# Head blocks of eight strips in the second attention, with a split output projection and fused layer norms

## The diff under test

The first query half of the second attention goes in three blocks of eight strips for each key half, in place of one of 16 and one of 8, and its values are summed in tiles of 256 queries, so that the two banks `O` hold four blocks. The output projection of the second half adds three pairs of heads (`opart`) before the last pair (`oproj`), and stays in PSUM: the statistics and the residual addition read it there, and the copy and the normalising on ScalarE go. The layer norms' mean and variance come from `bn_aggr` on VectorE, the rest of the factors from GpSimd; the mean's share of the first sum is added later on ScalarE (`shift`). At the end, `centre` on VectorE subtracts the mean and a fused operation scales and adds. The subtractions of `wsplit` go from VectorE to GpSimd. `PULL` and `SLACK` have new values throughout, and so does the order on all engines.

```diff
-BLOCKS2 = [(0, 0, 0), (0, 0, 1), (0, 1, 0), (0, 1, 1), (1, 0, 0)]
+HEAD_BLOCKS = 3
+BLOCKS2 = [(0, b, g) for b in range(2) for g in range(HEAD_BLOCKS)] + [(1, 0, 0)]
 def parts2(a, g):
-    return 3 if a else (4, 2)[g]
+    return 3 if a else 2
 def strips2(a, g):
-    first, n = (0, 6) if a else ((0, 16), (4 * HT, 8))[g]
+    first, n = (0, 6) if a else (8 * g, 8)
 def between(c):
-    return ([("oproj", c)] + norm_of("proj", c) + [("x1", c), ("stats", "y", c), ("norm", "xn", c)]
-            + [("xnT", c)])
+    return (([("opart", c)] if c else []) + [("oproj", c), ("stats", "proj", c), ("x1", c), ("stats", "y", c),
+                                             ("ypow", c), ("norm", "xn", c), ("xnT", c)])
 def finish(c):
-    out = [("resid", c), ("fproj", c)] + norm_of("f", c) + [("add", c), ("store", c)]
+    out = [("resid", c), ("shift", c), ("fproj", c), ("stats", "f", c), ("centre", c), ("add", c), ("store", c)]
 PATH:
-    "wsplit": "AV",  "stats": "VG", "norm": "A", "oproj": "PA", "x1": "V", "add": "V",
+    "wsplit": "AG",  "stats": "VG", "norm": "A", "oproj": "P", "opart": "P", "ypow": "G", "shift": "A", "centre": "V", ...
-SLACK, RESERVED = 1.43, 1
+SLACK, RESERVED = 0.51, 1
+        def sums2(k):
+            return O[k % 2][:, QUARTER * (k // 2 % 2):QUARTER * (k // 2 % 2) + QUARTER]
 pv2:
-                    for h in range(4):
-                        u, c0, n = (h // 2, QUARTER * (h % 2), QUARTER) if g else (h, 0, HALF)
-                        last = add(h, n, HT * b + step, 4 * g + h, u, c0, *ends)
+                    for i in range(4):
+                        last = add(i, HT * b + step, 4 + i if g == 2 else 2 * g + i // 2, i // 2, QUARTER * (i % 2), *ends)
 opart, oproj on TensorE:
+                    pairs = range(PAIRS - 1) if k == "opart" else range(PAIRS - 1, PAIRS) if c else range(PAIRS)
                     for t in range(HT):
-                        for p in range(PAIRS):
+                        for p in pairs:
 stats on VectorE:
-                V.tensor_tensor(sums[:, ts, :], st[:, ts, 1:3], st[:, ts, 4:6], ALU.add)
-                V.tensor_tensor(diff[:, ts], st[:, ts, 1], st[:, ts, 4], ALU.subtract).then_inc(link, 1)
-                ch.wait()
...
+                for t in range(HT * c, HT * c + HT):
+                    last = V.bn_aggr(moments[:, int(n != "y"), t, :], st[:, t, :])
 x1 on VectorE:
-                    last = V.tensor_tensor(x1[:, ts, :], x1[:, ts, :], ya[:, ts, :], ALU.add)
+                    for t in range(HT):
+                        x, at = x1[:, HT * c + t, :], HT * c + t
+                        last = V.scalar_tensor_tensor(out=x, in0=m[:, t * P:(t + 1) * P], scalar=rstd[:, 1, at:at + 1],
+                                                      in1=x, op0=ALU.mult, op1=ALU.add)
 add on VectorE:
-                    last = V.tensor_tensor(x1[:, ts, :], x1[:, ts, :], ya[:, ts, :], ALU.add)
+                    for t in range(HT * c, HT * c + HT):
+                        last = V.scalar_tensor_tensor(out=x1[:, t, :], in0=ya[:, t, :], scalar=rstd[:, 1, t:t + 1],
+                                                      in1=x1[:, t, :], op0=ALU.mult, op1=ALU.add)
 wsplit on GpSimd in place of VectorE:
+                add(lo, w, hi.bitcast(F32), ALU.subtract).then_inc(lowered, 1)
```

More of the change, by code:

```diff
@@ L194, in finish @@
 def finish(c):
-    out = [("resid", c), ("fproj", c)] + norm_of("f", c) + [("add", c), ("store", c)]
+    out = [("resid", c), ("shift", c), ("fproj", c), ("stats", "f", c), ("centre", c), ("add", c), ("store", c)]
     if c:
         return out
-    return [("wts", g) for g in range(GROUPS)] + [("o2T", g, b) for g in range(GROUPS) for b in range(2)] + [("aoT",)] + out
+    return ([("wts", g) for g in range(HEAD_BLOCKS)] + [("o2T", g, b) for g in range(HEAD_BLOCKS) for b in range(2)]
+            + [("aoT",)] + out)
 PVS = [("pv1", n, j) for n in range(STEPS) for j in range(len(GROUPS1[half_of(n)]))] + [
@@ L262, in time_of @@
     if k == "pv2":
-        return 1.05 if not item[1] and not item[3] else 1.2 if item[1] else 0.6
+        return 1.2 if item[1] else 0.6
     if k == "o2T":
-        return {"P": (0.6, 0.3)[item[1]], "V": ((0.5, 0.35), (1.8, 1.3))[item[2]][item[1]]}[engine]
+        return {"P": 0.5, "V": (0.36, 1.5)[item[2]]}[engine]
     if k == "unit1":
@@ L276, in time_of @@
         return {"P": 0.25, "A": 0.62}[engine]
+    if k == "oproj" and item[1]:
+        return 0.95
     return TIME[k][path_of(item).index(engine)]
@@ L289, in needs @@
             "norm": [("stats", stats_for(item[1]), c)], "y0T": [("norm", "x", c)], "xnT": [("norm", "xn", c)],
-            "V": [("y0T", c)], "x1": [("norm", "proj", c)], "resid": [("stats", "y", c), ("x1", c)],
+            "V": [("y0T", c)], "x1": [("stats", "proj", c)], "resid": [("ypow", c), ("norm", "xn", c)],
             "fproj": [("oev", 1, 0, 0) if c else ("aoT",)],
-            "add": [("norm", "f", c)], "store": [("add", c)],
-            "oproj": [("scale", n) for n in range(PAIRS * c, PAIRS * c + PAIRS)], "v2p": [("xnT", c)]}[k]
+            "add": [("stats", "f", c), ("shift", c), ("centre", c)], "store": [("add", c)],
+            "oproj": [("opart", c), ("scale", STEPS - 1)] if c else [("scale", n) for n in range(PAIRS)],
+            "v2p": [("xnT", c)]}[k]
         out[first] += [last(i) for i in before]
+    if k == "opart":
+        out["P"] += [(("scale", n), "V") for n in range(PAIRS, STEPS - 1)]
+    if k == "ypow":
+        out["G"].append((("stats", "y", item[1]), "V"))
+    if k == "shift":
+        out["A"] += [(("resid", item[1]), "A"), (("stats", "proj", item[1]), "G")]
+    if k == "centre":
+        out["V"].append((("stats", "f", item[1]), "V"))
     if k == "fproj":
@@ L297, in needs @@
     if k == "aoT":
-        out["P"] += [(("o2T", g, 1), "V") for g in range(GROUPS)]
+        out["P"] += [(("o2T", g, 1), "V") for g in range(HEAD_BLOCKS)]
     if k == "V":
-        out["P"].append((WSPLITS[-1], "V"))
+        out["P"].append((WSPLITS[-1], "G"))
     if k == "wsplit" and item[1]:
@@ L532, in increments @@
         out["rope_done"] = 1
-    if k == "stats":
+    if k in ("stats", "ypow"):
         out["pow_done"] = 1
+    if k == "stats" and item[1] == "proj":
+        out["shift_known"] = 1
+    if k == "wsplit":
+        out["lowered"] = 1
     if k == "clear":
@@ L546 @@
 PULL = {
-    "V 1": 68.4, "V 2": 1.3, "V 3": -0.9, "V 4": 7.4, "V 5": 5.7, "V 6": 8.3, "V 7": 30.5, "add 0": 11.2,
-    "add 1": 24.7, "aoT": 61.1, "clear": 8.2, "consts": -1.1, "fproj 0": -8.0, "fproj 1": 12.4, "masks": 3.6,
[21 rows of a table removed]
+    "V 0": 2.1, "V 1": -17.6, "V 2": 75.8, "V 3": -36.1, "V 4": -3.2, "V 5": 27.7, "V 6": 0.8, "V 7": -14.5,
+    "add 1": -9.6, "aoT": 23.4, "centre 0": -6.0, "clear": -9.0, "fproj 0": -0.7, "fproj 1": -49.0, "masks": 25.2,
[24 rows of a table added]
 }
-SLACK, RESERVED = 1.43, 1
+SLACK, RESERVED = 0.51, 1
 def takes_bank(item):
-    return item[0] in PE_JOBS or item[0] in ("unit1", "unit2")
+    return owner(item) == item and (item[0] in PE_JOBS or item[0] in ("unit1", "unit2"))
 ORDER, BANK_AT, BEFORE_IN_BANK, EXPECTED = list_schedule()
 SEMS = ("s_ready", "exp_done", "sum_done", "pv_done", "m_ready", "evac_done", "vec_done", "rope_done", "link",
-        "pow_done", "added", "cleared")
-RAISED_BY = dict(zip(SEMS, "PAGPPAVGVGGG"))
+        "pow_done", "added", "cleared", "lowered", "shift_known")
+RAISED_BY = dict(zip(SEMS, "PAGPPAVGVGGGGG"))
 AFTER = {}
@@ L680, in routed_kernel @@
         nmr = sb("nmr", [P, 2, NT])
+        nmr_proj = sb("nmr_proj", [P, NT])
+        moments = sb("moments", [P, 2, NT, 2])
+        widened = sb("widened", [P, 2, NT])
+        less = sb("less", [P, 2, NT])
         live_wb = sb("live_wb", [P, EXPERTS, 2])
         st = sb("st", [P, NT, 6])
[L684 to L689, removed]
         rstd = sb("rstd", [P, 2, NT])
@@ L695, in routed_kernel @@
         sems = {n: semaphore(n) for n in SEMS}
-        s_ready, exp_done, sum_done, pv_done, m_ready, evac_done, vec_done, rope_done, link, pow_done, added, cleared = (
+        s_ready, exp_done, sum_done, pv_done, m_ready, evac_done, vec_done, rope_done, link, pow_done, added, cleared, lowered, shift_known = (
             sems[n] for n in SEMS)
@@ L720, in bank_of @@
         def bank_of(item):
-            return ring[BANK_AT[item]]
+            return ring[BANK_AT[owner(item)]]
         def keys(n, h, b):
@@ L961, in pv2 @@
                         ends = kb == 0, kb == NT - 1
[L962 to L964 removed]
+                        add(0, kb, 0, i, 0, *ends)
+                        add(1, kb, 1, 2, QUARTER * i, *ends)
+                        last = add(2, kb, 0, i, QUARTER, *ends)
                 else:
                     ends = step == 0, step == HT - 1
[L967 to L969 removed]
+                    for i in range(4):
+                        last = add(i, HT * b + step, 4 + i if g == 2 else 2 * g + i // 2, i // 2, QUARTER * (i % 2), *ends)
```

(120 more changed lines are left out.)

102 lines of the change are left out of this document (52 added, 50 removed), and 49 rows, old and new, of tables (PATH, PULL).

## What the kernel has to compute

```python
# x: [8, 1024, 128] float32; LN is a layer norm without weights, eps 1e-5
def block(x):
    y = LN(x)
    q, k, v = (heads(y @ W.T, 8, 64) for W in (Wq, Wk, Wv))
    q, k = rope(q), rope(k)
    a = softmax(causal(q @ k.T / 8)) @ v               # 8 heads of 64, causal
    x = x + LN(merge(a) @ Wo.T)
    z = LN(x)                                          # normalised once more inside, with norm_w and norm_b
    # four experts: quarter e of the tokens uses only the first m = 128 >> e features
    q, k, v = per_quarter(LN(z) * norm_w + norm_b, q_w, k_w, v_w, biases)
    o = merge(softmax(q @ k.T / sqrt(128)) @ v)        # 8 heads of 16, not causal
    f = per_quarter(o[..., :m] @ o_w[:m, :m].T + o_b[:m], zeros behind m) + z
    return x + LN(f)
```

## Baseline

| what | value |
|---|---|
| time, median of 3 | 325.44 us |
| the profiled execution's own time | 326.43 us |
| its span on the slowest core | 324.9 us |
| TensorE busy | 251.7 us (77%) |
| VectorE busy | 178.7 us (55%) |
| ScalarE busy | 128.1 us (39%) |
| GpSimd busy | 127.4 us (39%) |
| spans of the eight cores | 320.5 to 324.9 us |

### Its profile

One profiled execution on the slowest core, in us unless ns is written; L12 is line 12 of the kernel. 1 busy time (PEld: TensorE's weight loads), 2 busy tenths in 40 slices (PEclk: granted clock), 3 DMA queues, 4 the chain that ended last, 5 costly groups with the idle time before them and its releaser, 6 DMA issues.

```text
span 324.9 us, 5653 instructions; the slowest of 8 cores (320.5 to 324.9 us)
## 1 busy us (share of the span) xinstructions
PE 251.7 (77%) x1372; PEld 152.3 (47%) x1372; DVE 178.7 (55%) x355; ACT 128.1 (39%) x253; POOL 127.4 (39%) x162
## 2 busy tenths in 40 slices
PE   0167949989799989989859698998686638899930
PEld 0066838655565634744445244444553213454520
DVE  7355666577586873187857352558012229764142
ACT  0633412241233243243555343434258710467632
POOL 6212432885175467657941275781012000000011
PEclk9995987999799999999968989999689955699995
DMA  4923677547154041401541430100000122000011
GB/s 128 270 72 83 152 180 171 109 109 169 40 119 110 23 111 33 99 0 28 129 96 32 96 93 21 31 4 19 20 0 0 26 69 62 1 4 0 3 32 32
DMA packets 17680, 22.55 MB, mean 69 GB/s; under 512 B 4092, under 2 KB 9906, under 8 KB 17650
## 3 DMA queue, kind: packets, MB, share of 16 engines
q1 hardware_dynamic: 17650, 22.20, 28.9%
HBM read 3.81 MB, written 0.52 MB: 13 GB/s over the span
## 4 chain that ended last, share of the span: by engine, by line
PE 46%; SPq 18%; DVE 12%; DMA 11%; issue 6%; ACT 4%; POOL 1%; DVEq 0%; ACTq 0%; POOLq 0%
SPq L818 7%; PE attn L921 7%; DMA steps<-hilo 6%; PE ring L993 6%; PE ring L1005 5%; PE ring L903 5%; PE attn L954 4%; SPq L844 4%; PE ring L934 3%; PE ring L904 3%; DVE mx L1473 3%; PE ring L1050 3%; DMA mask<-mask_in_dram 3%; PE ring L984 3%; PE ring L1027 2%
## 5 line engine op out<-in xcount | busy, mean ns | idle before, releaser
L1119 ACT ACTIVATE probs<-ring 128x512 f32<-128x512 f32 (+1 forms) x140 | 76.5, 574 | 92.9 <-PE ring L906 42.8
L1256 POOL TENSOR_TENSOR probs<-probs 128x256 f32<-128x256 f32 (+2 forms) x64 | 57.8, 914 | 19.2 <-ACT probs L1119 16.4
L1473 DVE TENSOR_REDUCE mx<-ring 128x1 fp32r<-128x512 f32 x60 | 37.7, 684 | 15.8 <-PE ring L1050 15.8
L1427 DVE TENSOR_REDUCE mx<-ring 128x1 f32<-128x512 f32 x64 | 35.8, 582 | 17.7 <-PE ring L1005 13.8
L1292 POOL TENSOR_TENSOR rstd<-var,neghalf 128x4 f32<-128x4 f32 (+1 forms) x8 | 9.4, 1172 | 91.3 <-DVE var L1374 91.1
L1269 POOL TENSOR_TENSOR rqk<-rtmp 128x256 f32<-128x256 f32 x32 | 24.8, 780 | 45.7 <-DVE rtmp L1405 43.4
L921 PE MATMUL attn<-probs,v 128*64 128x512 f32 (+3 forms) x192 | 40.7, 516 | 2.4 <-DVE ot L1442 1.1
L1005 PE MATMUL ring<-k,steps 128*128 128x512 f32 (+2 forms) x64 | 29.1, 474 | 11.7 <-DMA steps<-hilo 10.7
L1405 DVE TENSOR_TENSOR rtmp<-ring,rope 128x512 f32<-128x512 f32 x32 | 21.9, 687 | 19.9 <-PE ring L993 14.6
L903 PE MATMUL ring<-steps,k 128*128 128x512 f32 (+2 forms) x64 | 27.8, 435 | 3.9 <-ACT rqk L1209 2.4
L993 PE MATMUL ring<-y0t,qs 128*128 128x256 f32 x64 | 21.6, 338 | 5.4 <-DVE qs L1415 5.4
(11 more groups left out here) (123 smaller groups left out, 445.5 us busy)
## 6 DMA issues: line engine op xcount, KB each, us to landing
steps<-hilo SPq DMA_DIRECT2D x24, 256.0 KB, 3.9
steps<-hilo SPq DMA_DIRECT2D x24, 128.0 KB, 3.7
k<-hilo SPq DMA_DIRECT2D x8, 256.0 KB, 3.6
ot<-inverse SPq DMA_DIRECT2D x64, 32.0 KB, 1.9
rope<-rope_in_dram SPq DMA_DIRECT2D x2, 512.0 KB, 10.4
k<-hilo SPq DMA_DIRECT2D x8, 128.0 KB, 3.3
k<-hilo SPq DMA_DIRECT2D x16, 64.0 KB, 2.0
steps<-hilo SPq DMA_DIRECT2D x16, 64.0 KB, 2.0
```

Source lines behind the costliest of these rows:

```text
L1119: nc.scalar.activation(probs[:, SLOT_OF[u], c0:c1], bank_of(item)[:, c0:c1], ACT.Exp, scale=SCALE1 if item[0] == "unit1" else SCALE2).then ...
L1256: add(a[:, q0:], a[:, q0:], probs[:, SLOT_OF[u], c0:c0 + HALF - q0], ALU.add).then_inc(sum_done, 1)
L1427: last = V.tensor_reduce(dst[:, HT * h + qb:HT * h + qb + 1], m[:, 0:w], AX_X, ALU.max)
L1473: last = V.tensor_reduce(mx2[:, a, b, strip:strip + 1], m[:, :], AX_X, ALU.max)
```

## Expected

TensorE was taken to bound up to about 230 us, then one serial chain behind the first attention. Minus 8.2, 1.4 and 2.1 sum to minus 11.7; with plus 1 and two in hand, 325.4 became 316.5 us, range 311 to 322.5.

## Measured

Change in run time: +0.89%.

The changed kernel took 329.17 us (median of 15 runs) where the kernel before took 326.5 us beside it: ratio 1.0089, 95% interval 1.0057 to 1.012. It is slower by 0.9%, 2.9 us, where 9 us less were forecast. Whatever the kernel, some executions are a few per cent longer, with the cores of one die at a lower granted clock; the ratios leave them out and the medians don't, so the two can differ by some tenths of a per cent.

The account below looks back on a forecast made before the run.

Parts of the forecast that it names:

- The prediction's rival: First 230 us: new order packs worse by 8 us, GpSimd holds running sums, ending near 329; slower by over 1%: 0.07.
- the chain behind the first attention: Serial chain from the last `ot` (231.4 us) to the first `xn` (249.2): the change shortens it by 8.2 us.
- the moved projection: Behind the first attention: three quarters of the output projection (32 matmuls, 6.54 us) go ahead of the last scaling, minus 4.9.
- the end: Kernel's end: statistics give 0.6, normalising of 1.65 plus 0.69 becomes about 1.1; together minus 2.1, same store behind.
- the maxima owed later: Second key half: eight of sixteen maxima suffice before the combination; most is owed later at full clock, keeping about 1.4 us.
- what a new order may do to the first 230 us: First attention: plus 1 for weight differences on GpSimd at the start, two more us in hand for the new order.

## Review

### Why the prediction was wrong

The forecast was 316.5 us, a gain of 9; the measured ratio is 1.0089, a loss of 2.9 us. "Within 1%" had been given 12 in 100. The prediction's rival said near 329 us, which is the time that was measured, but its reasons were others: that TensorE's work packs worse by 8 us before the last `ot`, and that GpSimd's added work holds the running sums. TensorE was busy 134 to 137 us of the first 168 us on the eight cores, against 130 to 133 before, so up to there the new order packed better. That number was luck.

**The main cause.** The change splits each key half's maxima into three blocks of eight strips, and it comes with a new order in which ScalarE has a copy that waits for DMAs ahead of exponentials that don't. With the blocks put back to 16 and 8 strips (and TensorE's order in the second key half with them), and that copy behind the exponentials, the rest of the change kept, the kernel took 317.49 us, ratio 0.9689. The blocks and that order put back, with the copies left where they were, gave 323.03 us (0.9851); the copies moved alone gave 325.15 us (0.993). So the blocks with their order cost 2.4%, the place of the copies 1.6%, and they hid a gain of 3.1%.

**Right but for its price elsewhere: the chain behind the first attention.** The prediction took 8.2 us off the way from the last `ot` to the normalised `xn`: three quarters of the output projection ahead of it, no copy, shorter statistics, a fused addition. The trace has 18.48 us before and 11.19 after, 7.3 less; the estimates of the new operations (0.4 and 1.1 us) were measured at 0.38 and 1.13. About 1 us of what is missing is ScalarE's: the factors were ready at 243.79 and `xn` began at 244.85, behind two exponentials.

**Left out: where the moved projection goes.** Of the 8.2 us, 4.9 were three quarters of a projection of 6.54 us. Those 32 matmuls had run at a granted clock of 0.56. The 24 that were moved now run at 1.00 in a stretch that the prediction itself called bound by TensorE, and take 2.92 us there; it put nothing for them. From step 7's maximum row, for which the last exponentials of the first attention wait, to the last `ot` the changed kernel needs 37.6 to 37.9 us, the one before 33.5 to 33.6. The price is read from the traces; no run put the 24 matmuls back alone.

**Also lost: 1.2 us from `xn` to the first maximum.** On ScalarE the normalising for the residual (1.64 us, at 246.86) stands ahead of the copy of `xnT` at 248.40, which is 0.6 us more from `xn` to that copy than before. Then the projection's two matmuls took 2.04 us where they had taken 1.10: the granted clock from 249.5 to 252.9 us was 0.58, and 1.00 at the same place in the kernel before. On the two cores that kept 1.00 up to 253 us the way from `xn` to the first maximum was 15.3 to 15.4 us, on the other six 16.7 to 17.3, and before 14.6 to 15.5.

**Right in kind, too small: the end.** Expected was 2.1 less (the terms as written, 0.6 and 1.65 plus 0.69 minus 1.1, make 1.8); from the last output projection to the end it is 12.5 before and 9.7 after, 2.7 less.

**Wrong: that the maxima owed later cost less than those saved.** The step said that eight strips instead of sixteen before the first exponentials save 4.8 us, that the other eight are owed at full clock, and that about 1.4 stays. The first half of it is in the trace: the first combination comes 4.8 us sooner. The bill behind it was counted as eight matmuls and nothing else. From the first combination to the last projection core 0 needed 45.1 us for 35.8, 9.3 more: 5.8 of work and 3.5 of idle time. By line, the maxima's matmuls are busy 12.1 us for 9.2 and the value steps' 12.1 for 11.1 (eight matmuls of 256 columns take 0.64 us, where eight of 512 took 1.06, so the same work in two tiles is 1.28); the third block's combination and the transposes add 0.6, and these operations overlap one another less than before. That the idle time is that of TensorE, VectorE and ScalarE passing each block on once more is argued, not shown. On balance minus 4.8 and plus 9.3 is a loss of 4.5 us where 1.4 of gain was written. With the blocks back and the rest kept, the stretch from the first maximum to the last projection was 47.6 to 48.0 us on all cores, as in the kernel before (47.6 to 48.1) and not as in the changed one (52.3 to 54.7).

**Only part of it is the order in the last stretch.** The changed kernel finishes the last block's maxima when all units of the first query half are done, so that little covers the maximum row's way through ScalarE and DMA; on the slowest core TensorE is busy 1.5 of the 3.8 us from 296.9 to 300.7 and then runs at a granted clock of 0.51. With those maxima laid earlier the hole and the low clock went, and 0.7% came back, under a third of what the blocks cost.

**Too small: what a new order may do to the first 230 us.** The prediction put plus 1 and two in hand for it, and the last `ot` came 3.0 us later, so the number is right by its size, and that is luck too: two losses that were not looked for, the moved projection and a hole, stand against a lead. The hole is the work of one in-order queue. ScalarE stood 9.6 us before the copy of the third projection, and TensorE 9.7 behind it. That it isn't merely time which SyncE's queue would have taken anyway was shown both ways: with the copy behind six exponentials (the fourth projection's copy and the first maxima moved with it) the kernel took 1.6% less, and with this one copy put two exponentials earlier in the kernel before it took 328.94 us, ratio 1.0071. About four tenths of TensorE's idle time was not to be had, since SyncE's queue stays where it is: with the hole away TensorE was busy 16.3 us of the 20 from 180 on, and 20.0 with it.

The Trainium skill, Perfetto Trace Analysis, Tensor Engine Instruction, says of VectorE, ScalarE and GpSimd that they are "strict FIFO". The 9.61 us of idle time ahead of the waiting copy, with exponentials standing behind it, agree with it.

What stays open is whether three blocks could pay in another order than the two that were run, and whether the costs of the blocks and of the copies are independent beyond their sum. Why the scheduler put the copy there is argued, not shown: its table has 2.0 us for the stacking of a projection and 2.6 for the spreading, and the trace has 4.94 and 5.26 of issues alone.

### What to carry to other kernels

When a block is cut smaller so that the next engine may start sooner, count what the cut adds behind it (each block's own hand-overs, narrower tiles, the deferred work) against the head start; where the stretch behind is nearly full, the head start comes back with interest. When a change brings a new order, look for every operation that waits on a DMA and ask what stands behind it in its engine's queue. Price a group of DMAs by their issues on the queue, one after the other, and not by one landing. When work is taken out of a chain, price it again where it goes: in a stretch that TensorE fills it is not free.

### What the runs showed of the hardware

- Half the columns were not half the time: value steps of eight matmuls with 32 output rows took 0.64 us for 256 columns and 1.06 us for 512, at a granted clock of 1.00.
- The clock fell behind a short hole. On core 2 TensorE did three small groups between 296.9 and 300.7 us, and from 300 to 310 the granted clock was 0.51, the 1.2 GHz level; value steps of twelve matmuls that take 1.06 us at 2.4 GHz took 1.93 and 1.60. On the four cores with a mean granted clock of 0.86 or 0.87 the last stretch was 52.3 to 52.4 us, on this one, with 0.80, 54.7. With the last block's maxima laid earlier, and no such hole, seven of the eight cores had 1.00 from 300 to 310 us.
- Eight DMA issues of SyncE in a row took 4.8 to 5.9 us, 0.60 to 0.74 each, at 64 KB as at 32, and 40 in a row held the queue from 165 to 192 us. The Trainium skill, DMA: Bandwidth & Descriptors, Anatomy of one DMA, puts a fixed cost of about 2.0 us on a DMA that GpSimd issues; the ones here are issued by SyncE, and their medians of 1.8 to 2.0 us to landing come near it, but the queue's time was the issues.
